# Attention scores: two products over 64 feature rows each in place of two over 128, half as many masked key copies, mask products first

## The diff under test

The masked keys hold four slices instead of eight. Slice j keeps the 16 features of head j (rows 16j to 16j+15, within 0 to 63) and those of head j+4 (within 64 to 127). The first product of an image contracts rows 0 to 63 of the queries and of all four slices, the second rows 64 to 127; each still gives four heads by 65 keys in a PSUM bank of its own. VectorE makes 4 copies instead of 8 for each half group, 3, 2 and 3 of them in slots 5, 6 and 7 (5, 5 and 6 before). In the masked attention both mask products now stand ahead of both score products.

```diff
@@ -59,7 +59,7 @@
 C_TOKB, C_CLS, C_BZ, C_BG, C_B, C_A = range(6)
 C_ATT = 6
 C_HEAD = 12
-NCOL = C_HEAD + H
+NCOL = C_HEAD + H // 2
 
 R_BOUT, R_GAMMA, R_BETA, R_BO0, R_BO1, R_G1, R_B1 = range(7)
 NROW = 7
@@ -141,7 +141,7 @@
             return ap, start + n
 
         at = 0
-        keysM, at = carve(at, D, (2, GI, H, S))
+        keysM, at = carve(at, D, (2, GI, H // 2, S))
         qT, at = carve(at, D, (2, GT))
         vals, at = carve(at, S, (2, GI, H, HA))
         outT, at = carve(at, D, (2, GT))
@@ -1068,7 +1068,7 @@
         JOB_SLOT = {"f": 1, "g2": 2, "t": 3, "k": 4, "gr": 0, "q": 5, "v": 6, "g": 7}
 
 
-        KEYS = {5: ((0, 0, 5),), 6: ((0, 5, H), (1, 0, 2)), 7: ((1, 2, H),)}
+        KEYS = {5: ((0, 0, 3),), 6: ((0, 3, H // 2), (1, 0, 1)), 7: ((1, 1, H // 2),)}
 
 
         SETTLE_AT = {1: (0, 1), 2: (2,), 3: (3,), 4: (4,)}
@@ -1189,12 +1189,15 @@
                             pe.wait_ge(q["empty"]["q1"], g + (L + 1))
 
                         after(pe, q["diff_ready"], n + (N0 - 1))
+                        if layer == 0:
+                            for k in range(2):
+                                pe.matmul(ps[0:S, 2 * p + k, 0:HALF], identb[0:S, 0:S], maskb[:, :],
+                                          start=True, stop=False)
                         for k in range(2):
                             bank = ps[0:S, 2 * p + k, 0:HALF]
-                            if layer == 0:
-                                pe.matmul(bank, identb[0:S, 0:S], maskb[:, :], start=True, stop=False)
-                            last = pe.matmul(bank, qT[:, gp, b * S:(b + 1) * S],
-                                             keysM[:, gp, b, 4 * k:4 * k + 4, :].rearrange("p h s -> p (h s)"),
+                            half = slice(k * D // 2, (k + 1) * D // 2)
+                            last = pe.matmul(bank, qT[half, gp, b * S:(b + 1) * S],
+                                             keysM[half, gp, b, :, :].rearrange("p h s -> p (h s)"),
                                              start=(layer == 1), stop=True)
                         last.then_inc(q["scores_mm"], 1)
                     ok, n = img(i, m, -1)
@@ -1400,7 +1403,7 @@
                                     keysM[:, gp, 4 * h:4 * h + 4, hd, :],
                                     keysT[:, h * HALF:(h + 1) * HALF].rearrange("p (a s) -> p a s", s=S),
                                     cols[:, C_HEAD + hd:C_HEAD + hd + 1], None, ALU.mult)
-                            if b == H:
+                            if b == H // 2:
                                 last.then_inc(q["keysM_ready"], 1)
                     if m in (3, 4) and layer == 0 and has(i + 2, 0, G):
                         combine(i + 2, par, m - 3)
@@ -1598,9 +1601,9 @@
 
         return np.concatenate([w, b.reshape(E, 4, 128).transpose(0, 2, 1)], 2)
 
-    heads = np.zeros((D, H), np.float32)
+    heads = np.zeros((D, H // 2), np.float32)
     for h in range(H):
-        heads[h * DK:(h + 1) * DK, h] = 1.0
+        heads[h * DK:(h + 1) * DK, h % (H // 2)] = 1.0
     cols = np.concatenate([np.stack([
         f["L0_tok_b"], f["L0_tok_class_token"][0], f["L0_attn_b_in"][:D], f["L0_attn_b_in"][D:], f["L0_attn_B"],
         f["L0_attn_A"], f["L1_attn_b_Q"], f["L1_attn_b_K"], f["L1_attn_b_V"], f["L1_ffn_bq"], f["L1_ffn_bk"],
```

## The program it belongs to

```python
# first attention (masked)
q = (x @ W_Q + b_Q).reshape(bs, S, h, dk).transpose(0, 2, 1, 3)
k = (x @ W_K + b_K).reshape(bs, S, h, dk).transpose(0, 2, 1, 3)
scores = jnp.einsum('bhqd,bhkd->bhqk', q, k) / jnp.sqrt(jnp.asarray(dk, x.dtype))
scores = jnp.where(mask, scores, -jnp.inf)
p_attn = jax.nn.softmax(scores, axis=-1)
...
# second attention (no mask)
scores = jnp.einsum('bqhd,bkhd->bhqk', q, k) / jnp.sqrt(jnp.float32(HD))
attn = jax.nn.softmax(scores, axis=-1)
```

## The kernel as it stood

| quantity | value |
|---|---|
| time, median of 3 runs | 1218.8 us (1205.65 to 1219.62) |
| profiled execution: its own time | 1224.08 us |
| profiled execution: span of the trace | 1222.5 us |
| mean granted TensorE clock | 0.812 |
| TensorE matmuls busy | 935.4 us (77%) |
| TensorE weight loads busy | 757.8 us (62%) |
| VectorE busy | 724.1 us (59%) |
| ScalarE busy | 396.5 us (32%) |
| GpSimd busy | 480.9 us (39%) |

### Its profile

How to read it: one execution, slowest core, us unless ns; L and a number is a source line. 1 busy time by engine, 2 the same in 40 slices (tenths; PEclk the granted TensorE clock), 3 DMA queues, 4 the chain that set the end, 5 groups by cost and what they waited for, 6 DMA issues and landing times. The chain is left out here.

```text
span 1222.5 us, 24201 instructions
## 1 busy us (share of the span) xinstructions
PE 935.4 (77%) x7040; PEld 757.8 (62%) x7041; DVE 724.1 (59%) x2516; ACT 396.5 (32%) x1114; POOL 480.9 (39%) x516
## 2 busy tenths in 40 slices
PE   6799899622499943998999996999989888269900
PEld 2355455422499942777888874887877777269900
DVE  0388778875155533676788864659787874512212
ACT  0111111100255521343555552435444443045500
POOL 0124566647333327544364000022244443632065
PEclk9899889755699975696999996769788886579955
DMA  9465450001588851000000000000000000177423
GB/s 362 191 278 203 178 223 21 18 18 44 162 245 239 243 162 37 22 16 15 12 20 12 1 1 1 2 1 2 4 8 9 9 9 10 33 198 211 119 66 78
DMA packets 56043, 106.43 MB, mean 87 GB/s; under 512 B 10835, under 2 KB 32516, under 8 KB 52636
## 3 DMA queue, kind: packets, MB, share of 16 engines
q1 hardware_dynamic: 41064, 81.80, 20.4%
q0 software_dynamic: 11264, 20.17, 6.1%
q10 hardware_dynamic: 3636, 3.48, 0.9%
HBM read 88.48 MB, written 16.91 MB: 86 GB/s over the span
## 5 line engine op out<-in xcount | busy, mean ns | idle before, releaser
L1209 PEld LDWEIGHTS ps<-arena 65*65 65x65 f32 x2048 | 161.6, 156 | 34.3 <-issue 17.4
L290 POOL TENSOR_SCALAR spread<-mv 104x5 f32<-104x5 f32 x40 | 9.7, 242 | 423.5 <-DVE mv L277 423.4
L1196 PE MATMUL ps<-arena 128*65 128x260 f32 x512 | 163.3, 431 | 4.0 <-DVE arena L1399 3.8
L1209 PE MATMUL ps<-arena 65*65 65x17 f32 x2048 | 157.3, 221 | 5.2 <-ACT arena L1284 5.1
L426 PE MATMUL ps<-arena,wp 128*128 128x512 f32 (+1 forms) x304 | 146.3, 627 | 11.6 <-DMA wp<-in_wpr 11.6
L766 POOL DMA_INDIRECT slots<-xf_all,slot x120 | 136.2, 1135 | 45.6 <-issue 33.4
L1334 DVE TENSOR_REDUCE peak<-ps 65x8 f32<-65x520 f32 x128 | 88.5, 692 | 73.1 <-PE ps L1196 73.1
L1269 ACT ACTIVATE arena<-ps 65x455 f32<-65x455 f32 x128 | 70.0, 547 | 180.8 <-PE ps L1217 167.1
L955 PE MATMUL ps<-arena 128*128 128x128 f32 x896 | 122.4, 281 | 0.0
L955 PEld LDWEIGHTS ps<-arena 128*128 128x128 f32 x896 | 112.2, 197 | 1.1 <-issue 0.4
L926 POOL DMA_DIRECT2D arena<-slots x112 | 61.1, 545 | 127.5 <-PE ps L946 96.3
(11 more groups left out here) (169 smaller groups left out, 1616.1 us busy)
## 6 DMA issues: line engine op xcount, KB each, us to landing
arena<-in_xa SPq DMA_DIRECT2D x24, 1536.0 KB, 10.3
arena<-in_up SPq DMA_DIRECT2D x112, 258.0 KB, 3.5
arena<-slots POOLq DMA_DIRECT2D x112, 64.0 KB, 3.4
results<-arena SPq DMA_DIRECT2D x56, 128.0 KB, 3.4
stored_out<-h_tok SPq DMA_DIRECT2D x8, 260.0 KB
down_w<-in_down SPq DMA_DIRECT2D x1, 2048.0 KB
slots<-xf_all,slot POOLq DMA_INDIRECT x120
arena<-results,slot_now POOLq DMA_INDIRECT x80
```

The lines of the kernel that those rows point to most:

```text
L1196: last = pe.matmul(bank, qT[:, gp, b * S:(b + 1) * S], keysM[:, gp, b, 4 * k:4 * k + 4, :].rearrange("p h s -> p (h s)"), start=(layer == ...
L1209: last = pe.matmul(ps[0:S, 6, h * HA:(h + 1) * HA], probT[:, p, h, :], vals[:, gp, b, h, :], start=True, stop=True)
```

## On the chip

Slower: a run takes 8.0% more time than it did.

The changed kernel takes 1314.66 us, the median of ten runs (1302.61 to 1330.05), against 1219.21 us of the kernel before, measured beside it (1205.65 to 1230.18). The ratio is 1.0802, with a 95% interval of 1.0744 to 1.086: slower by 8%. Ratios here leave disturbed runs out, so they can differ a little from the quotient of two medians. The profiled execution took 1327.5 us, with a span of 1325.9 us.

What follows compares the result with a forecast made beforehand. The prediction took TensorE to set the pace in the attentions. Savings of 18 us from fewer key copies and 27 us from overlapped passes gave 1218.8 - 45 = about 1174 us, range 1138 to 1204 us.

Steps and rivals of the forecast that it cites:

- the strongest way to the other side: In the attentions: granted clock falls from about 0.85 to 0.72, kernel about 1250 us; slower by over 2% given 0.05.
- TensorE sets the pace in the attentions: In the attentions: TensorE is the pacing engine, busy 460.8 of the 500 us from 500 to 1000.
- 18 us from fewer key copies: Waits after the key copies in slots 5 to 7: about 1.1 us saved for each of 16 image groups.
- One of four passes hidden, 27 us: Score products: second and third pass overlap, hiding 0.22 us for each of 128 images, 28 us at full clock, 27 counted.
- Putting the masks first changes no work and sets the two score products side by side: Masked attention: moving the mask products ahead only makes the two score products adjacent; no saving of its own.

## Looking back

### Why the prediction was wrong

The forecast was 1174 us in a range of 1138 to 1204; the kernel takes 1314.7 us, 8% more than before.

**The main cause.** TensorE's granted clock fell in the attentions from 0.89 and 0.81 (masked, second) to 0.62 and 0.63, because each score product contracts 64 rows in place of 128. The clock goes between its two levels, 2.4 and 1.2 GHz, and the changed kernel spends most of the attentions at the lower one. With half the key copies and all 128 rows in both products the kernel took 1191.9 us at 0.95 and 0.84; with nothing changed but the number of contracted rows, to 65, it took 1414.9 us at 0.57 and 0.58. At full clock the four score passes of an image take 1.04 us in either, so the difference is the clock and not the work. Why fewer rows lower the clock, no run shows. The Trainium skill says in "TensorE: Matmul & The Clock Gate", section "What's actually happening", that the gate is set by how busy TensorE has been. Here TensorE was busy 94% of the masked attention before, 95% after and 96% with 65 rows, at clocks of 0.89, 0.62 and 0.57: the busy share of the profile didn't tell the loss ahead, the contracted rows did.

**The step that failed.** The prediction took the granted clock of the attentions, about 0.85, as it was, and kept its fall as the strongest way to the other side, with 0.05 for slower. It also gave the wrong ground for such a fall, less work between waits. The size was too small too: it named 0.72 and 1250 us. Had the clock stayed at 0.85, the kernel would have come out faster, not far from the forecast. The kernel with half the copies and all 128 rows needs 447 us of attentions at full clock, the overlap takes about 20 off (below), and 427 / 0.85 is 502 us in place of 535: about 33 us faster, some 1186 us. That is an estimate from the product of length and clock, and it counts waits.

**TensorE sets the pace in the attentions.** Right: it is busy 95% of them after, and their time followed its clock.

**18 us from fewer key copies.** Right in direction, too large as a wait. Alone, with 128 rows kept, the fewer copies brought 2% (ratio 0.9796, about 27 us). TensorE's idle time in the attentions fell by only 9 us, from 44 (535 - 491) to 35 (502 - 467), and their length at full clock by 6 (453 to 447). The rest is a clock that rose from 0.89 and 0.81 to 0.95 and 0.84, which the prediction didn't count; that the time of this kernel comes out beyond the 18 us is luck. Whether the shorter waits raised the clock, or the other values that this variant streams (32 other than zero in each key column, in place of 16), was not tested.

**One of four passes hidden, 27 us.** The forecast supposed that the passes keep their order and only the second and the third overlap. The overlap was larger: the passes run in pairs, and the four take 0.66 us where they took 1.04, 0.38 us less for each of 128 images, 49 us at full clock. More than half of it is lost around the pairs. In the masked attention of the kernel before, at full clock, the last transpose ahead of the masks and the first of the weighted values:

```profile
651.89 0.22 PE L1230 MATMUL ps<-ident,arena 65*65 65x65 f32 x1
...
653.06 1.07 PE L1209 MATMUL ps<-arena 65*65 65x17 f32 x16
```

In the masked attention of the changed kernel, also at full clock, TensorE's matmuls (PE) and weight loads (PEld) and a set of VectorE's copies, in order of time:

```profile
652.27 0.22 PE L1233 MATMUL ps<-ident,arena 65*65 65x65 f32 x1
652.27 0.17 PEld L1194 LDWEIGHTS ps<-maskb,identb 65*65 65x65 bf16 x2
652.33 0.39 PE L1194 MATMUL ps<-maskb,identb 65*65 65x260 bf16 x2
...
652.64 0.20 PEld L1199 LDWEIGHTS ps<-arena 64*65 64x65 f32 x4 [0.20 <-issue]
652.64 0.66 PE L1199 MATMUL ps<-arena 64*65 64x260 f32 x4
...
653.23 1.02 PEld L1212 LDWEIGHTS ps<-arena 65*65 65x65 f32 x16 [0.39 <-issue]
...
655.44 0.87 DVE L1402 TENSOR_SCALAR arena<-arena,cols 128x260 f32<-128x260 f32 x3
```

The copies are short now: three in 0.87 us, where six took 2.29 us. But the weight loads stand 0.20 us before the 64-row products and 0.39 us after them, and the profile shows nothing that they wait for. The Trainium skill, page "TensorEngine Tiling (Array Packing)", section "Key Properties", says that a change of tiling mode drains TensorE; these rows are in line with it. From the transpose to the weighted values it is 1.17 us before (651.89 to 653.06) and 0.96 us after (652.27 to 653.23), 0.21 us less; in the second attention 0.94 us (909.38 to 910.32) and 0.84 us (900.38 to 901.22), 0.10 us less. Over 64 images in each attention that is about 20 us at full clock, where 28 were forecast; an estimate from single images. So the size came out near by two misses that offset each other in part: an overlap nearly twice as large, and a cost of the 64-row form that the forecast left out. That cost shows by itself where nothing overlaps: with both products on rows 0 to 63 the attentions need 432 us at full clock, with both on rows 0 to 64 they need 415.

**Putting the masks first changes no work and sets the two score products side by side.** Right. With 128-row products the order moved nothing (ratio 1.0021). With the masks put back between the 64-row products the kernel took 1412.4 us, since the masked attention went from 314 to 396 us: the overlap is lost and there are two more changes of form in each image, at a clock of 0.56.

### What to carry to other kernels

When a kernel lives on TensorE and its granted clock is neither 0.5 nor 1.0 throughout, put the clock into the sum as a term of its own: write down how many rows each large product contracts before and after, and run the change once with the rows filled. Here splitting products over 128 rows into halves took about 20 us away at full clock, and the attentions with it and with the fewer copies became 104 us longer. The fewer copies alone, with all 128 rows in the products, gained 2%. Where products on half the rows are wanted all the same, keep the two halves side by side, with as few changes between their form and the others as can be.

### What the runs showed of the hardware

- Score products that contract 64 or 65 rows instead of 128 brought the granted clock of the attentions down to 0.56 to 0.63, at a TensorE that was busy 95 to 99% of each attention. It isn't the number of values other than zero: the kernel before streams key columns with 16 such rows of 128 and has 0.89 and 0.81, and the run on rows 0 to 64 streams columns with 16 or 17 of 65 and has 0.57 and 0.58.
- Two products on different halves of the rows ran in pairs (0.66 us for four passes of 260 columns at full clock, 1.09 with both products on the same half, 1.04 on all rows).
- A product of 8 columns over 64 rows for each image, with nothing else changed, cost about 6% (ratios of 1.0417 and 0.9796 to the kernel before). In one image at full clock it took 0.30 us, and the granted clock of the attentions was 0.83 and 0.75 in place of 0.95 and 0.84. Whether the few columns or the change of form lowers the clock stays open.
- Two changes more for each image between 64-row products and others made the masked attention 22 us longer (396 against 374 us, both without overlap and at a granted clock of 0.56).
